# Score products of a Mamba2 block on 64 lanes instead of a zero-padded 128

## The chip, the cores and the metric

One core of one Trainium2 chip runs the whole program. The metric is the device time of one execution in microseconds (us). The engines are PE (TensorE matmul; PEld is its weight load), DVE (VectorE), ACT (ScalarE), POOL (GpSimd) and SP (SyncE, which here issues all transfers).

## What is computed

The input is x, 8 sequences of 512 tokens with 256 channels, in float32. A layer norm is followed by two Mamba2 scans, one forward in time (d = 0) and one reversed (d = 1), and the sum of both goes back onto x; then comes a second layer norm and a linear layer with a low-rank correction. The scan of one direction is:

```python
def step(h, inp):
    dA_t, dt_t, B_t, C_t, x_t = inp
    dBx = jnp.einsum('bh,bn,bhp->bhpn', dt_t, B_t, x_t)
    h = dA_t[:, :, None, None] * h + dBx
    y = jnp.einsum('bn,bhpn->bhp', C_t, h)
    return (h, y)
```

B and C have 64 values (n) per token, shared by the 8 heads (h).

## The kernel before, in words

A sequence is cut into 4 chunks of 128 tokens. Within a chunk the scan is written as products of matrices: the scores G = B Cᵀ of the chunk (128 x 128, contracted over the 64 values of n), masked to the times that may see each other, multiplied head by head with decays, and then with the inputs x. Between chunks a state of 64 x 64 per head is carried on.

The tile `bcm` holds B of direction d on lanes 0 to 63 and C on lanes 64 to 127, for all 512 tokens. A product contracts over lanes, so B and C must stand on the same lanes. For that, `copy_c` (L293) has SP send three copies of C for each sequence and direction: to the lower and to the upper half of `cc`, and to the lower half of `cz`. The upper half of `cz` is set to zero once, by `zeros` (L1291) on DVE. `scores` (L551) then does four products (one per chunk) on all 128 lanes: the stationary operand is the whole of `bcm`, the moving one `cz`, whose zeros cancel the lanes of C. They fill the PSUM tile `gm`, which DVE masks (`scores` of DVE, L1428) and uses in `weights` (L1436). `cc` is read by POOL (`decayed_c`, L1913), which scales it by decays for the carried state.

The order of work on each engine is written out by hand: a start, a loop of six turns and an unrolled seventh, and an end. Each turn holds one `reversed_scan` (direction 1 of sequence b) and one `forward_scan` (direction 0 of sequence b + 1), in which the projections of the next direction and the mixing, norm and feed-forward steps of the last sequence stand between the scan's own steps. On PE, `scores` stands in three surroundings:

- `forward_scan` (7 times): `x_tokens` 0 (L548), `scores`, `x_tokens` 1 and 2 (L548), then a projection (L488 to L490).
- `reversed_scan` (7 times): `norm_transposed` (L472), `scores`, `state` 0 and 1 (L568), then a projection.
- once at the start (`first_scan`, between two `x_tokens`) and once at the end (`last_scan`, between `x_tokens` and `state`).

`x_tokens`, `norm_transposed` and `norm2_transposed` (L681) are transposes of 128 x 128. Other products use part of the array: `state` and `intra` (L581) fill 64 of its columns, `inter` (L599) 64 of its rows and 64 of its columns, and one product of the start (`fold` with n = 8, L463) 32 of its rows.

A helper, `alone(eng)` (L240), adds to a semaphore that nobody reads; the waits ahead of it are then held by that instruction. It stands ahead of `inter`, of `s_transposed` and of some other steps.

Of the kernel before, what the change touches and what calls it, by code (L numbers as in the profile page):

```python
# [26 lines left out]
P = 128  # L27
NB, T, D = 8, 512, 256
DI, NS, NH, HP = 512, 64, 8, 64
KW = 4  # L30
DPROJ = 2 * DI + 2 * NS + NH
Q = 128
# [42 lines left out]
def build(nc, x, consts, selcol, win, convw, convb, dtb, alog, dskip, normw, woutT, wo, bo, ffT, ffb, vrT, cT, out):  # L75
    with ExitStack() as ctx:
        def sb(name, shape, dt=F32):
            return ctx.enter_context(nc.sbuf_tensor(name, shape, dt))

        def sem(name):  # L80
            return ctx.enter_context(nc.semaphore(name))
# [57 lines left out]
        xs = sb("xs", [P, 2, KI, T])  # L139
        bcm = sb("bcm", [P, 2, T])  # L140
        cc = sb("cc", [P, 2, T])
        cz = sb("cz", [P, T])
        sz = sb("sz", [P, 2, KI, T])
        xdt = sb("xdt", [P, NC, DI])
        xw = sb("xw", [P, NC - 1, DI])
# [26 lines left out]
        def banks(name, n):  # L172
            return [ctx.enter_context(nc.psum_tensor(f"{name}{i}", [P, T], F32)) for i in range(n)]

        pj, py, mi = banks("pj", 3), banks("py", 2), banks("mi", 2)
        gm, = banks("gm", 1)
# [46 lines left out]
        cc_loaded = [sem("cc_loaded_f"), sem("cc_loaded_b")]  # L223
# [13 lines left out]
        def alone(eng):  # L237


            eng.sem_inc(passed, 1)  # L240
# [5 lines left out]
        def _(sp):  # L246
# [45 lines left out]

            def copy_c(b, d):  # L293
                sp.wait_ge(bc_ready, 2 * b + d + 1)
                for dst in (cc[0:NS, d, :], cc[NS:P, d, :], cz[0:NS, :]):
                    sp.dma_start(dst, bcm[NS:P, d, :]).then_inc(cc_loaded[d], 16)

            def put_rows(phase, it, b, d):
# [146 lines left out]
        def _(pe):  # L445
# [103 lines left out]
                mm.then_inc(full, 1)  # L549

            def scores(phase, it, b, d):  # L551
                pe.wait_ge(cc_loaded[d], 48 * (b + 1))
                pe.wait_ge(m_ready, 2 + NH * (2 * b + d))
                for c in range(NC):
                    mm = pe.matmul(gm[:, Q * c:Q * c + Q], bcm[:, d, Q * c:Q * c + Q], cz[:, Q * c:Q * c + Q],  # L555
                                   start=True, stop=True)
                mm.then_inc(gm_full, 1)

# [715 lines left out]
        def _(dve):  # L1274
# [13 lines left out]
                dve.memset(dtb_sb[:], 0.0)  # L1288
                dve.memset(halves[:], -0.5).then_inc(setup_done, 1)

            def zeros():  # L1291
                dve.memset(cz[NS:P, :], 0.0).then_inc(setup_done, 1)

            def split_low(d, g, k):
                dve.wait_ge(w_hi_ready[d][g], k + 1)
                dve.tensor_tensor(w_lo[:, d, k, WIN[g]], raw_w[d][k][:, WIN[g]], w_hi[:, d, k, WIN[g]].bitcast(F32),
                                  ALU.subtract).then_inc(w_lo_ready[d][g], 1)

            def split_dt_low():
                dve.wait_ge(wdt_hi_ready, 1)  # L1300
                dve.tensor_tensor(wdt_both[:, :, 2 * NH:4 * NH], wdt[:, :, 0:2 * NH], wdt_both[:, :, 0:2 * NH].bitcast(F32),
                                  ALU.subtract).then_inc(wdt_lo_ready, 1)
                dve.wait_ge(a_exp, 1)
                dve.tensor_scalar(abc[:], arow[:].unsqueeze(1).broadcast_to([P, NC, 2 * NH]), -1.0, None,
                                  ALU.mult)
# [5 lines left out]
            def norm1_bn(b, c):  # L1311
                if isinstance(b, int) and b == 0:
                    dve.wait_ge(x_first[c], 16)
                else:
                    dve.wait_ge(x_loaded, 16 * b)
                dve.bn_stats(st1[:, c, :], xin[:, c, :]).then_inc(ln1_stats, 1)

            def norm1_aggr(b, c):
                dve.wait_ge(ln1_stats, NC * b + c + 1)
                alone(dve)  # L1320
                dve.bn_aggr(mv1[:, c, :], st1[:, c, :]).then_inc(ln1_mv, 1)

            def norm_low(phase, it, b, k):
                ps, free = misc(phase, it, f"a{k}")
                dve.wait_ge(xnt_hi_ready, KD * b + k + 1)
                dve.tensor_tensor(xnt_lo[:, k, :], ps[:], xnt_hi[:, k, :].bitcast(F32), ALU.subtract).then_inc(free, 1)  # L1326

            def soft_in(phase, it):
                ps, free = misc(phase, it, "dtt")
                parts = ps[:, 0:4 * NCH].rearrange("p (c l n) -> p c n l", c=NC, l=2)  # L1330
                dve.tensor_reduce(v[:], parts, mybir.AxisListType.X, ALU.add).then_inc(free, 1)

            def soft_abs(phase, it):
                bank, used = misc_use(phase, it, "dtt")
                dve.wait_ge(mi_free[bank], used + 2)
                dve.scalar_tensor_tensor(na[:], v[:], -1.0, v[:], ALU.mult, ALU.min).then_inc(na_ready, 1)

            def soft_one(b):
                dve.wait_ge(e_ready, b + 1)
                dve.tensor_scalar(u1[:], e[:], 1.0, None, ALU.add).then_inc(u_ready, 1)  # L1340

            def soft_du(b):
                dve.wait_ge(u_ready, b + 1)
                dve.tensor_scalar(du[:], u1[:], -1.0, None, ALU.add).then_inc(du_ready, 1)

            def soft_dd(b):
                dve.wait_ge(du_ready, b + 1)
                dve.scalar_tensor_tensor(dd[:], du[:], 0.0, du[:], ALU.is_equal, ALU.add).then_inc(dd_ready, 1)

            def soft_rq(b):  # L1350
                dve.wait_ge(dd_ready, b + 1)
                dve.reciprocal(rq[:], dd[:]).then_inc(rq_ready, 1)

            def soft_ratio(b):
                dve.wait_ge(ln_ready, b + 1)
                dve.wait_ge(rq_ready, b + 1)
                dve.tensor_tensor(r1[:], lnu[:], rq[:], ALU.mult).then_inc(r1_ready, 1)

            def soft_fill(b):
                dve.wait_ge(r1_ready, b + 1)  # L1360
                dve.scalar_tensor_tensor(r2[:], du[:], 0.0, r1[:], ALU.is_equal, ALU.add).then_inc(r2_ready, 1)
# [37 lines left out]
            def conv(b, d, t, s):  # L1399

                u = 2 * b + d
                bank, used = pj_use(b, d, t)
                to = slice(s, T) if d == 0 else slice(0, T - s)
                of = slice(0, T - s) if d == 0 else slice(s, T)
                if s == 1:
                    dve.wait_ge(conv_first, NCONV * u + t + 1)
                else:
                    dve.wait_ge(conv_step[s - 1], NCONV * u + t + 1)
                i = dve.scalar_tensor_tensor(xc[:, t, to], pj[bank][:, of], cw[:, d, t, KW - 1 - s:KW - s],  # L1409
                                             xc[:, t, to], ALU.mult, ALU.add)  # L1410
                i.then_inc(pj_free[bank] if s == KW - 1 else conv_step[s], 1)
# [364 lines left out]
            def opening():  # L1776
                norm1_bn(0, 0)
                norm1_bn(0, 1)
                norm1_bn(0, 2)
                norm1_bn(0, 3)  # L1780
                norm1_aggr(0, 0)
                norm1_aggr(0, 1)
                norm1_aggr(0, 2)
                norm1_aggr(0, 3)
                split_low(0, 0, 0)
                norm_low("start", 0, 0, 0)
                split_low(0, 0, 1)
                norm_low("start", 0, 0, 1)
                split_dt_low()
                conv(0, 0, 0, 1)  # L1790
                soft_in("start", 0)
                soft_abs("start", 0)
                conv(0, 0, 1, 1)
                soft_one(0)
                conv(0, 0, 0, 2)
                soft_du(0)
                conv(0, 0, 1, 2)
                soft_dd(0)
                conv(0, 0, 0, 3)
                soft_rq(0)  # L1800
                split_low(0, 1, 0)
                conv(0, 0, 1, 3)
                conv(0, 0, 2, 1)
                conv(0, 0, 2, 2)
                soft_ratio(0)
                conv(0, 0, 2, 3)
                soft_fill(0)
                soft_log1p(0)
                dt_value(0, 0)
                dt_decay(0, 0)  # L1810
                split_low(0, 1, 1)
                conv(0, 0, 3, 1)
                split_low(1, 0, 0)
                dt_floor(0, 0)
                conv(0, 0, 4, 1)
                conv(0, 0, 3, 2)
                s_copy("start", 0, 0)
                conv(0, 0, 4, 2)
                zeros()
                s_neg("start", 0, 0)  # L1820
                conv(0, 0, 3, 3)
                s_rest("start", 0, 0)
                conv(0, 0, 4, 3)
                split_low(1, 0, 1)
                split_low(1, 1, 0)
                fold_ffn()
                split_low(1, 1, 1)

            setup()
            opening()  # L1830
            dve.wait_ge(f_loaded, 16 * 8)
            first_scan()
# [315 lines left out]
```

## Time and profile before

| | |
|---|---|
| median of 3 runs | 633.09 us (632.95 to 633.33) |
| the profiled execution | 633.48 us, of which its span 631.6 us |
| PE busy | 598.1 us (95%) |
| ACT busy | 551.9 us (87%) |
| DVE busy | 477.6 us (76%) |
| POOL busy | 349.4 us (55%) |
| transfers | 70.71 MB, mean 112 GB/s |

The span is the time between the first and the last instruction that the profiler saw; the execution's time has some 1.9 us more around it. A matmul's busy time is a model: products overlap in the array, so the distance from one start to the next says what a product costs, and not its own duration. A float32 product is recorded as two passes, so the four products of `scores` are eight.

### The profile page before, as it was taken

The page shows a single profiled execution, that of the slowest core. Times are in us where ns is not written, and L with a number is a line of the kernel's source. Part 1 is how long each engine was busy: PE and PEld are TensorE (multiplying, and loading weights), DVE is VectorE, ACT ScalarE, POOL GpSimd, SP SyncE. Part 2 cuts the span into 40 slices and gives each one's busy share as a digit, 9 for nine tenths or more (in the row PEclk, how much of TensorE's full clock was granted, in tenths as well). Part 3 has the DMA queues.
Part 4 walks back from the last instruction along what each step waited for, and adds up shares of the span by engine and source line. Part 5 has one row for each costly group of instructions (what it writes and reads, how often), then busy time and mean ns, then how long its engine had stood idle before and what let it go on. Part 6 is the DMA issues. An engine that isn't in the chain of part 4 may idle for free.

```text
span 631.6 us, 14046 instructions
## 1 busy us (share of the span) xinstructions
PE 598.1 (95%) x4380; PEld 472.2 (75%) x4380; DVE 477.6 (76%) x1007; ACT 551.9 (87%) x1236; POOL 349.4 (55%) x367
## 2 busy tenths in 40 slices
PE   1997999999999999999999999999999999999896
PEld 1675678877888777877788777877778778787674
DVE  3679677985979779786879869796788869687453
ACT  3699999979998999979999899989999799988932
POOL 1015746577464854757375764748446673748713
PEclk9999999999999999999999999999999999999896
DMA  7533703327260541507232361505424171515400
GB/s 220 149 127 117 238 22 117 88 75 204 57 179 5 163 146 50 160 11 259 64 122 63 111 198 25 185 1 186 122 77 133 50 226 27 149 38 145 135 1 33
DMA packets 43545, 70.71 MB, mean 112 GB/s; under 512 B 8000, under 2 KB 30592, under 8 KB 43520
## 3 DMA queue, kind: packets, MB, share of 16 engines
q1 hardware_dynamic: 43520, 70.40, 37.2%
q8 instruction: 13, 0.21, 0.2%
q14 instruction: 12, 0.10, 0.0%
HBM read 59.37 MB, written 4.72 MB: 101 GB/s over the span
## 4 chain that ended last, share of the span: by engine, by line
PE 82%; DVE 5%; ACT 4%; POOL 3%; issue 2%; DMA 1%; SPq 1%; POOLq 0%; DVEq 0%
PE mi L622 18%; PE pj L488 10%; PE pj L490 9%; PE pj L489 9%; PE py L581 8%; PE py L599 4%; PE mi L688 4%; PE mi L568 4%; PE mi L548 3%; PE gm L555 2%; PE mi L608 2%; PE mi L681 2%; DVE xdt L1421 2%; ACT bs L969 1%; PE mi L472 1%
## 5 line engine op out<-in xcount | busy, mean ns | idle before, releaser
L1409 DVE SCALAR_TENSOR_TENSOR xc<-pj,cw,xc 128x510 f32<-128x510 f32 (+2 forms) x240 | 173.9, 738 | 13.7 <-ACT xc L936 12.8
L969 ACT ACTIVATE bs<-bs,s_all 128x128 f32<-128x128 f32 x512 | 161.1, 388 | 0.0
L488 PE MATMUL pj<-xnt_hi,w_hi 128*128 128x512 f32 x288 | 122.0, 424 | 4.1 <-DVE xnt_lo L1326 3.4
L1928 POOL TENSOR_TENSOR yg<-yg,sz 128x512 f32<-128x512 f32 x60 | 76.7, 1284 | 86.0 <-DVE yg L1455 85.5
L490 PE MATMUL pj<-xnt_hi,w_lo 128*128 128x512 f32 x288 | 114.5, 398 | 0.0
L622 PE MATMUL mi<-wc,yg 128*128 128x256 f32 x480 | 114.2, 389 | 0.3 <-DVE ss L1468 0.3
L489 PE MATMUL pj<-xnt_lo,w_hi 128*128 128x512 f32 x288 | 114.4, 397 | 0.0
L622 PEld LDWEIGHTS mi<-wc,yg 128*128 128x128 f32 x480 | 89.4, 191 | 16.1 <-issue 4.7
L1436 DVE TENSOR_TENSOR bs<-bs,gm 128x512 f32<-128x512 f32 x128 | 85.1, 680 | 10.6 <-ACT bs L975 10.6
L936 ACT ACTIVATE xc<-pj,cb,cw 128x512 f32<-128x512 f32 x80 | 60.7, 767 | 31.9 <-PE pj L490 31.7
L975 ACT ACTIVATE bs<-bs 128x512 f32<-128x512 f32 x128 | 78.6, 622 | 1.5
L1421 DVE TENSOR_TENSOR xdt<-mi,dt 128x512 f32<-128x512 f32 x64 | 43.3, 686 | 42.6 <-PE mi L548 42.1
L1907 POOL TENSOR_TENSOR xw<-xdt,w_end 128x512 f32<-128x512 f32 x48 | 49.2, 1045 | 46.1 <-ACT w_end L954 42.7
L488 PEld LDWEIGHTS pj<-xnt_hi,w_hi 128*128 128x128 f32 x288 | 54.7, 190 | 26.6 <-issue 10.1
L1936 POOL TENSOR_TENSOR sqsum<-sqsum,sq 128x512 f32<-128x512 f32 x45 | 57.8, 1285 | 29.1 <-ACT sq L989 28.3
L581 PE MATMUL py<-bs,xdt 128*64 128x128 f32 x1024 | 69.4, 278 | 0.7 <-DVE bs L1436 0.5
L581 PEld LDWEIGHTS py<-bs,xdt 128*64 128x64 f32 x1024 | 56.2, 137 | 16.9 <-issue 8.1
L1913 POOL TENSOR_TENSOR es<-cc,es 128x384 f32<-128x384 f32 x64 | 64.2, 1009 | 4.0 <-DMA es<-rows_dram 3.9
L490 PEld LDWEIGHTS pj<-xnt_hi,w_lo 128*128 128x128 f32 x288 | 54.7, 190 | 12.8
L489 PEld LDWEIGHTS pj<-xnt_lo,w_hi 128*128 128x128 f32 x288 | 54.9, 191 | 10.0
L1455 DVE SCALAR_TENSOR_TENSOR yg<-xs,dsk,py 128x512 f32<-128x512 f32 x64 | 46.6, 738 | 4.7 <-PE py L599 4.7
L548 PE MATMUL mi<-cst,xs 128*128 128x128 f32 x256 | 38.4, 278 | 1.7 <-ACT xs L945 0.3
(150 smaller groups left out, 968.2 us busy)
## 6 DMA issues: line engine op xcount, KB each, us to landing
bs<-rows_dram SPq DMA_DIRECT2D x64, 512.0 KB, 5.0
es<-rows_dram SPq DMA_DIRECT2D x128, 96.0 KB, 4.1
cc<-bcm SPq DMA_DIRECT2D x32, 128.0 KB, 2.5
xres<-in_x SPq DMA_DIRECT2D x8, 512.0 KB, 3.9
out<-ot SPq DMA_DIRECT2D x32, 128.0 KB, 1.9
xin<-in_x SPq DMA_DIRECT2D x7, 512.0 KB, 4.4
cz<-bcm SPq DMA_DIRECT2D x16, 128.0 KB, 3.1
rows_dram<-s_rows SPq DMA_DIRECT2D x128, 4.0 KB
```

The costliest lines, as they stand in the source:

```text
L488: pe.matmul(ps[:], hi(k), xnt_hi[:, k, :], start=(k == 0), stop=False)
L489: pe.matmul(ps[:], hi(k), xnt_lo[:, k, :], start=False, stop=False)
L490: mm = pe.matmul(ps[:], lo(k), xnt_hi[:, k, :], start=False, stop=(k == KD - 1))
L581: pe.matmul(py[bank][HP * half:HP * half + HP, Q * c:Q * c + Q], xdt[:, c, HP * h:HP * h + HP], bs[:, h, Q * c:Q * c + Q], start=(c == 0), ...
L622: mm = pe.matmul(ps[:, D * i:D * i + D], yg[:, d, t, Q * c:Q * c + Q], wc[:, d, t, :], start=(t == 0), stop=(t == KI - 1))
L936: nc.scalar.activation(xc[:, t, :], pj[bank][:], ACT.Identity, bias=cb[:, d, t:t + 1], scale=cw[:, d, t, KW - 1:KW]).then_inc(conv_first, 1)
L969: i = nc.scalar.activation(bs[:, h, Q * c:Q * c + Q], bs[:, h, Q * c:Q * c + Q], ACT.Relu, bias=s_all[:, d, 0, c, h:h + 1], scale=-1.0)
L975: nc.scalar.activation(bs[:, h, :], bs[:, h, :], ACT.Exp, scale=-1.0).then_inc(decayed, 1)
L1409: i = dve.scalar_tensor_tensor(xc[:, t, to], pj[bank][:, of], cw[:, d, t, KW - 1 - s:KW - s], xc[:, t, to], ALU.mult, ALU.add)
L1436: dve.tensor_tensor(bs[:, h, :], bs[:, h, :], gm[:], ALU.mult).then_inc(m_ready, 1)
L1913: pool.tensor_tensor(es[:, p, LATER[d]], cc[:, d, LATER[d]], es[:, p, LATER[d]], ALU.mult).then_inc(c2_ready, 1)
L1928: pool.tensor_tensor(yg[:, d, p, :], yg[:, d, p, :], sz[:, d, p, :], ALU.mult).then_inc(yg_ready, 1)
```

## The change

`cz`, its zeroing and its transfer go. The scores are products of the 64 lanes of B with the copy of C on these lanes, which is in `cc` already. The wait for the copies counts two transfers per sequence in place of three, and `alone` now stands ahead of the products.

```diff
-        cz = sb("cz", [P, T])
...
             def copy_c(b, d):
                 sp.wait_ge(bc_ready, 2 * b + d + 1)
-                for dst in (cc[0:NS, d, :], cc[NS:P, d, :], cz[0:NS, :]):
+                for dst in (cc[0:NS, d, :], cc[NS:P, d, :]):
                     sp.dma_start(dst, bcm[NS:P, d, :]).then_inc(cc_loaded[d], 16)
...
             def scores(phase, it, b, d):
-                pe.wait_ge(cc_loaded[d], 48 * (b + 1))
+                pe.wait_ge(cc_loaded[d], 32 * (b + 1))
                 pe.wait_ge(m_ready, 2 + NH * (2 * b + d))
+                alone(pe)
                 for c in range(NC):
-                    mm = pe.matmul(gm[:, Q * c:Q * c + Q], bcm[:, d, Q * c:Q * c + Q], cz[:, Q * c:Q * c + Q],
+                    mm = pe.matmul(gm[:, Q * c:Q * c + Q], bcm[0:NS, d, Q * c:Q * c + Q], cc[0:NS, d, Q * c:Q * c + Q],
                                    start=True, stop=True)
                 mm.then_inc(gm_full, 1)
...
-            def zeros():
-                dve.memset(cz[NS:P, :], 0.0).then_inc(setup_done, 1)
...
                 conv(0, 0, 4, 2)
-                zeros()
                 s_neg("start", 0, 0)
```

No instruction changes its place on any engine.

## Rows read from the trace of the kernel before

In the timelines the columns are: start in us, time from the first start to the last end in us, engine, line, operation, output and inputs, rows*columns of the array that are used (on PE), sizes, number of instructions, and in brackets the engine's idle time before, with what ended it.

**Rows 1.** The page: busy time by engine, and the chain that ended last, by engine.
```profile
PE 598.1 (95%) x4380; PEld 472.2 (75%) x4380; DVE 477.6 (76%) x1007; ACT 551.9 (87%) x1236; POOL 349.4 (55%) x367
...
PE 82%; DVE 5%; ACT 4%; POOL 3%; issue 2%; DMA 1%; SPq 1%; POOLq 0%; DVEq 0%
```

**Rows 2.** Waits of PE from 149.12 to 222.23, one turn: total us, times, longest.
```profile
PE mi L681 <- ACT xn L1003: 0.3, 1, 0.3
PE mi L518 <- issue: 0.2, 1, 0.2
```

**Rows 3.** Timeline of PE around the scores of one forward scan.
```profile
181.38 0.60 PE L548 MATMUL mi<-cst,xs 128*128 128x128 f32 x4
181.82 1.06 PE L555 MATMUL gm<-cz,bcm 128*128 128x128 f32 x8
182.71 1.04 PE L548 MATMUL mi<-cst,xs 128*128 128x128 f32 x8
```

**Rows 4.** Timeline of PE later in that scan, with steps on 64 columns or rows.
```profile
205.65 0.44 PE L681 MATMUL mi<-cst,xn 128*128 128x128 f32 x2 [0.27 <-ACT xn L1003]
206.02 1.09 PE L581 MATMUL py<-bs,xdt 128*64 128x128 f32 x16
207.04 0.44 PE L681 MATMUL mi<-cst,xn 128*128 128x128 f32 x2
207.32 1.89 PE L688 MATMUL mi<-wff,xn2t 128*128 128x256 f32 x8
209.04 0.38 PE L681 MATMUL mi<-cst,xn 128*128 128x128 f32 x2
209.36 0.89 PE L599 MATMUL py<-es,hst 64*64 64x128 f32 x24
```

**Rows 5.** Timeline of PE in the start, narrow windows around the 32-row product (L463).
```profile
36.73 0.59 PE L459 MATMUL mi<-bs 128*128 128x256 f32 x2
...
37.26 1.13 PE L463 MATMUL mi<-bs 32*128 32x256 f32 x4
...
37.58 0.37 PE L463 MATMUL mi<-bs 32*128 32x256 f32 x1
...
37.79 0.37 PE L463 MATMUL mi<-bs 32*128 32x256 f32 x1
...
38.31 0.50 PE L488 MATMUL pj<-xnt_hi,w_hi 128*128 128x512 f32 x1
```

**Rows 6.** Timelines of DVE and ACT, the norm of that forward scan.
```profile
201.01 0.48 DVE L1476 SCALAR_TENSOR_TENSOR xres<-mi,rms,xres 128x256 f32<-128x256 f32 x1 [0.60 <-PE mi L622]
...
204.99 0.60 ACT L1003 ACTIVATE xn<-xres,shift,rstd 128x256 f32<-128x256 f32 x1 [0.17 <-POOL shift L1888]
```

**Rows 7.** Timelines of PE, PEld and DVE around the scores of one reversed scan.
```profile
149.12 1.06 PE L555 MATMUL gm<-cz,bcm 128*128 128x128 f32 x8
...
150.15 0.20 PEld L568 LDWEIGHTS mi<-xw,btok 128*64 128x64 f32 x4 [0.17 <-DVE xnt_lo L1326]
150.81 0.23 PEld L568 LDWEIGHTS mi<-xw,btok 128*64 128x64 f32 x4 [0.46 <-issue]
...
149.40 1.29 DVE L1326 TENSOR_TENSOR xnt_lo<-mi,xnt_hi 128x512 fp32r<-128x512 f32 x2 [0.83 <-ACT xnt_hi L904]
```

**Rows 8.** Timeline of PE after the scores of the first and of the last scan.
```profile
50.05 0.41 PE L526 MATMUL mi<-al,cst 128*128 128x32 f32 x2 [0.41 <-DVE al L1379]
...
58.28 0.65 PE L568 MATMUL mi<-xw,btok 128*64 128x256 f32 x4 [1.72 <-ACT s_rows L922]
...
590.15 0.65 PE L568 MATMUL mi<-xw,btok 128*64 128x256 f32 x4 [1.21 <-DVE hst L1446]
```

**Rows 9.** Instructions that touch cz: duration ns min/median/max, first and last start; the transfers' landing.
```profile
L296 SPq DMA_DIRECT2D cz<-bcm x16: 596/597/609, 29.2 to 577.3; - x16
L1292 DVE MEMSET cz<- x1: 485/485/485, 35.3 to 35.3; 64x512 f32 x1
...
DMA to landing us min/median/max: 2.4/3.1/5.7
```

## Prediction

> **What bounds the kernel now.** I read the page first: PE is busy for 598.1 us of the span of 631.6 us, and 82% of the chain that ended last is PE's own work [rows 1]. ACT comes second at 87%, so the next question is whether PE waits for it. The waits of PE over one turn of the loop (149.12 to 222.23, 73.11 us) hold two entries of 0.3 and 0.2 us [rows 2]: in the steady state PE has about 0.5 us of idle time in 73. A change of a tenth of a microsecond in PE's pace is therefore a change of the kernel's, unless it falls right ahead of one of these waits. Neither wait is for a transfer.
>
> Next, the pace. Around the scores of a forward scan the starts on PE are 181.38 for four transposes, 181.82 for eight passes of the scores, 182.71 for what follows [rows 3]. That is 0.44 / 4 = 0.11 us per pass of a transpose and 0.89 / 8 = 0.111 us per pass of the scores, with nothing lost at either border. The 128 lanes, half of them zeros, are free of any seam.
>
> Later in the same scan the array is cut differently, and there are seams [rows 4]. Two transposes at 0.11 should take 0.22 us to the next start. Ahead of the product on 64 rows and 64 columns (L599) they take 209.36 - 209.04 = 0.32: 0.10 is lost going in. Just after a product on 64 columns (L581) they take 207.32 - 207.04 = 0.28: 0.06 more, since the first weights are loaded while no product runs.
>
> **The change, part by part.**
>
> *What it removes.* Sixteen transfers to cz: SP spends 0.597 us on issuing each, and they land in 3.1 us [rows 9]. No wait of PE in a turn is for a transfer [rows 2], so I cost the shorter queue at nothing, between 0 and the 0.5 us per turn that PE waits at all. The memset of 0.485 us on DVE at 35.3 [rows 9] lies in the start; PE waits there later for DVE and for ACT anyway (0.41 and 1.72 us) [rows 8]. I cost it at nothing too; at most it gives its 0.485 us.
>
> *What stays.* The same eight passes per call, each with 128 columns of weights and 128 columns streamed, only on 64 rows. The row count should not change the pace: inside the product on 32 rows, passes of 256 columns start 37.79 - 37.58 = 0.21 us apart [rows 5], and on the full array (eight passes from 207.32 to 209.04) 0.215 us [rows 4]. The Trainium skill, "TensorEngine Tiling (Array Packing)", section "Theoretical Speedup", gives up to twofold for a contraction of 64 lanes or fewer, which it has from tiles that run side by side; by that factor the scores would lose 0.44 us a call, and no run here shows it for one tile alone. All four products of a call are on lanes 0 to 63, one tile, so the sum goes by the row: no gain.
>
> *What it adds: two seams.* The trace has no product on 64 rows and 128 columns. Its nearest row is L463, 32 rows and 128 columns [rows 5]. Going in: the two full passes before it take 37.26 - 36.73 = 0.53 against 2 x 0.215 = 0.43, so 0.10, the same as at L599. First load inside: its first pass takes 37.58 - 37.26 = 0.32 against 0.215, so 0.10. Coming out: its last two passes take 38.31 - 37.79 = 0.52 against 0.43, so 0.09. First load afterwards: 0.06, if transposes follow [rows 4]. One visit between transposes costs 0.10 + 0.10 + 0.09 + 0.06 = **0.35 us**. Its bounds: 0.19 if both first loads are hidden, and nothing if a change of rows alone leaves no seam; a gain is excluded by the equal pace.
>
> *The added instruction.* `alone` holds the wait for `m_ready`, which the first weight load held before. Behind it on PE stand the products themselves. Ahead of L599 stands the same instruction, ahead of L581 none, and the seams are alike: 0.10 with it; without it 206.02 - 205.65 = 0.37, less 0.22 and less 0.06 for the first load after the idle time, is 0.09 [rows 4]. Nothing, then.
>
> *Forward scans, 7 times.* Both seams are new, 0.35 us each. Does a later wait take it back? The one wait that follows is at L681, 0.27 us for ACT's norm [rows 4]. That norm hangs on PE: DVE stood idle for 0.60 us until PE's mixing product was done (201.01), and ACT's scaling was 0.17 us idle until POOL had its factors (204.99) [rows 6]. If PE comes later, so does this whole chain, and the wait stays as long. 7 x 0.35 = **2.45 us**.
>
> *Reversed scans, 7 times.* `state` on 64 columns follows, so the seam coming out is paid already, and only 0.10 + 0.10 = 0.20 is new. The first load of `state` comes at 150.15, 0.14 after the scores' last slot (149.12 + 0.89 = 150.01): 0.09 of seam and 0.05 of waiting for DVE. It would now come 0.15 later. The second `state` loads at 150.81, since DVE's second subtraction ends at 149.40 + 1.29 = 150.69 [rows 7]; the first needs only two passes of 0.215 and a first load of 0.06 as above, to 150.64. So 0.17 us of waiting stand behind the 0.15, and DVE's subtractions do not depend on the scores. Cost 0 here, with 0.02 to spare; if that cover is gone, 7 x 0.15 = 1.05 us.
>
> *Start and end.* After the scores of the first scan PE waits 0.41 and later 1.72 us, after those of the last scan 1.21 us [rows 8]; each is more than 0.35. Nothing.
>
> *Sum.* 2.45 us. The profiled execution took 633.48 us (span 631.6 and 1.9 around it), 0.39 above the median of 633.09. In its terms 635.9 us; against the median **635.5 us**, 0.39% slower.
>
> **The rivals.**
>
> *A, not slower: the seam is swallowed at L681.* If ACT's norm came when it does now, whatever PE does, the wait of 0.27 would shrink with each delay, and a turn would lose 0.35 - 0.27 = 0.08: 7 x 0.08 = 0.6 us, 633.7 us. It decides if the chain DVE, POOL, ACT has more slack than the 0.60 and 0.17 us of idle time suggest. For it: ACT is at 87%. Against it: those two idle times end with PE's and POOL's work [rows 6]. To the same side belongs that a change of rows alone leaves no seam: 633.1 us. Against that, L463 changes rows alone and shows one [rows 5].
>
> *B, much slower: each load inside the 64 rows stands alone.* Then all seven further passes of a call also cost the 0.10 us that the first one does, 0.74 a call: 5.1 us in the forward scans, and 7 x (0.74 + 0.15 - 0.17) = 5.0 us in the reversed ones, 645.6 us. Against it: only the first pass of L463 was long, the next was 0.21 [rows 5]. For it: that pass streams 256 columns, long enough to hide a load that 128 might not. The Trainium skill, "TensorE: Matmul & The Clock Gate", section "The mechanism" of its Part 3, has weights loaded beside a running product only where the row groups differ; by that rule B would hold. The trace contradicts it in the full array: the scores' loads and products share all rows and still pass every 0.111 us [rows 3].
>
> *C: half the rows, half the time.* Passes of 0.055 us save 0.44 a call and give 0.35 back. In the reversed scans PE would wait for DVE instead [rows 7]; in the forward ones 7 x 0.09 = 0.6 us are gained: 632.5 us, no measurable change. Against it is the equal pace on 32 rows.
>
> *D, faster: the queue.* SP loses 16 x 0.597 = 9.6 us of issuing. If that removed both of PE's waits, 7 x 0.5 = 3.5 us, and there were no seam, 629.6 us. Against it: neither wait names a transfer [rows 2].
>
> **How the numbers follow.** The forecast has 0.75; A has 0.13 (0.08 for the swallowing, 0.05 for no seam), B 0.06, C 0.03, D 0.03. The likeliest case by itself reaches from 634.4 us (0.19 per visit) to 636.6 us (the reversed cover gone). The range of 633.4 to 636.8 us adds the swallowed seam and leaves out no seam, B, C and D, 0.17 in all. A measurement of this kernel can tell some 0.2%, 1.3 us, from no change. Slower by more: the forecast and B, 0.81. Within it: A and C, 0.16. Faster: D, 0.03.
>
> **What would show it.** In the profile after: eight passes of the scores still 0.11 us apart; from the transposes' last start to the scores' first 0.20 us in place of 0.11, and the first of them some 0.21 long; the transposes after them starting 0.20 later than the last pass; a forward scan 0.35 us longer; the second `state` of a reversed scan as late after the transposes as now; turns of 73.45 us in place of 73.1. Wrong it would be if a turn keeps 73.1 us (A), if the passes are 0.2 apart (B), or if a wait shorter than before stands at L681.

## The result, and the profile after

The changed kernel takes 635.99 us (median of 20 executions, 632.88 to 639.17) against 632.77 us for the kernel before (median of 20, 630.98 to 635.86). The ratio is 1.0048, 95% interval 1.0031 to 1.0064: slower by half a per cent, 2.0 to 4.1 us. The profiled execution took 635.25 us, with a span of 633.5.

The page, busy time by engine and the chain that ended last:

```profile
PE 602.2 (95%) x4380; PEld 473.5 (75%) x4380; DVE 477.1 (75%) x1006; ACT 552.9 (87%) x1236; POOL 349.6 (55%) x367
...
PE 84%; DVE 5%; ACT 4%; POOL 2%; issue 2%; SPq 1%; DMA 1%; POOLq 0%; DVEq 0%
```

Against [rows 1], PE has 4.1 us more of busy time for the same 4380 passes, and a larger share of the chain. DVE lost its one memset; PEld's busy time rose by 1.3 us, and nothing else moved by more than 1.0.

The timeline of PE around the scores of a forward scan, which answers to [rows 3] (`x_tokens` is now L547, the projection L487):

```profile
181.71 0.60 PE L547 MATMUL mi<-cst,xs 128*128 128x128 f32 x4
182.24 1.16 PE L555 MATMUL gm<-cc,bcm 64*128 64x128 f32 x8
183.33 1.09 PE L547 MATMUL mi<-cst,xs 128*128 128x128 f32 x8
184.18 0.47 PE L487 MATMUL pj<-xnt_hi,w_hi 128*128 128x512 f32 x1
```

Read the starts alone. From the first transposes to the scores: 182.24 - 181.71 = 0.53 us, where it was 0.44. From the scores to the next transposes: 1.09, where it was 0.89. From those to the projection: 0.85, where the same eight passes took 183.51 - 182.71 = 0.80 before; the start of that projection is a line that [rows 3] lacks:

```profile
183.51 0.47 PE L488 MATMUL pj<-xnt_hi,w_hi 128*128 128x512 f32 x1
```

That is 0.09 + 0.20 + 0.05, or 0.34 to 0.35 us per forward scan.

Where the 0.20 lies shows in the form of the passes. All 128 passes of the scores, the kernel before first, then the changed one (duration in ns: lowest, median, highest):

```profile
L555 PE MATMUL gm<-cz,bcm x128: 275/275/275, 48.1 to 588.7; 128*128 128x128 f32 x128
```

```profile
L555 PE MATMUL gm<-cc,bcm x128: 272/272/374, 47.3 to 591.2; 64*128 64x128 f32 x128
```

The median fell by 3 ns of 275, and the highest rose by 0.10 us: that is the first pass of each visit (16 of the 128). A duration is a model, so here are starts of this visit, from narrow windows: the second and third pass, then the eighth.

```profile
182.45 0.38 PE L555 MATMUL gm<-cc,bcm 64*128 64x128 f32 x2
...
183.12 0.27 PE L555 MATMUL gm<-cc,bcm 64*128 64x128 f32 x1
```

From the second pass to the eighth there are six steps in 183.12 - 182.45 = 0.67 us, 0.11 each: half the rows is not half the time. The first step takes 182.45 - 182.24 = 0.21, so 0.10 is lost there, and the transposes come 183.33 - 183.12 = 0.21 after the last pass, so another 0.10 is lost coming out.

Around the scores of a reversed scan, PE, PEld and DVE, answering to [rows 7]:

```profile
149.53 1.16 PE L555 MATMUL gm<-cc,bcm 64*128 64x128 f32 x8
...
149.53 0.96 PEld L555 LDWEIGHTS gm<-cc,bcm 64*128 64x128 f32 x8 [0.17 <-issue]
150.61 0.20 PEld L568 LDWEIGHTS mi<-xw,btok 128*64 128x64 f32 x4
151.13 0.23 PEld L568 LDWEIGHTS mi<-xw,btok 128*64 128x64 f32 x4 [0.32 <-issue]
...
149.72 1.29 DVE L1323 TENSOR_TENSOR xnt_lo<-mi,xnt_hi 128x512 fp32r<-128x512 f32 x2 [0.84 <-ACT xnt_hi L904]
```

In the kernel before, the loads of the same scores ran ahead of their products:

```profile
149.01 0.97 PEld L555 LDWEIGHTS gm<-cz,bcm 128*128 128x128 f32 x8
```

There the first load began 0.11 us ahead of the first pass (149.12). Now both begin at 149.53, after 0.17 us in which no weights were loaded: that is the first load that nothing hides.

The first `state` now loads with no wait for DVE. The second still comes 0.12 us after DVE's second subtraction (149.72 + 1.29 = 151.01, load at 151.13), as before (150.69 and 150.81): the later scores are swallowed there.

One turn, from one reversed scan's scores to the next, can be read as the distance of two such starts: 222.99 - 149.53 = 73.46 us, where it was 222.23 - 149.12 = 73.11. The waits of PE in that turn, answering to [rows 2], are the same two:

```profile
PE mi L681 <- ACT xn L1003: 0.3, 1, 0.3
PE mi L517 <- issue: 0.2, 1, 0.2
```

### The profile page after: what moved, and what is told of

It is laid out like the page before. It is cut to its first block, busy times and chain, and to the rows that moved or that the text cites. A ratio compares the mean times of both kernels' runs of the same rounds, so it can differ in the third digit from the quotient of the medians.

```text
span 633.5 us, 14041 instructions
## 1 busy us (share of the span) xinstructions
PE 602.2 (95%) x4380; PEld 473.5 (75%) x4380; DVE 477.1 (75%) x1006; ACT 552.9 (87%) x1236; POOL 349.6 (55%) x367
## 4 chain that ended last, share of the span: by engine, by line
PE 84%; DVE 5%; ACT 4%; POOL 2%; issue 2%; SPq 1%; DMA 1%; POOLq 0%; DVEq 0%
PE mi L622 17%; PE pj L487 11%; PE pj L489 9%; PE pj L488 9%; PE py L581 9%; PE py L599 4%; PE mi L688 4%; PE mi L568 4%; PE mi L547 4%; PE gm L555 3%; PE mi L608 2%; DVE xdt L1418 2%; PE mi L681 2%; PE mi L471 1%; POOL rstd L1852 1%
## 5 line engine op out<-in xcount | busy, mean ns | idle before, releaser
L487 PE MATMUL pj<-xnt_hi,w_hi 128*128 128x512 f32 x288 | 122.2, 424 | 4.0 <-DVE xnt_lo L1323 3.2
L1418 DVE TENSOR_TENSOR xdt<-mi,dt 128x512 f32<-128x512 f32 x64 | 43.3, 687 | 42.2 <-PE mi L547 41.7
L487 PEld LDWEIGHTS pj<-xnt_hi,w_hi 128*128 128x128 f32 x288 | 54.6, 190 | 26.5 <-issue 10.1
L547 PE MATMUL mi<-cst,xs 128*128 128x128 f32 x256 | 38.9, 280 | 1.7 <-ACT xs L945 0.3
```

The source lines that it names most:

```text
L487: pe.matmul(ps[:], hi(k), xnt_hi[:, k, :], start=(k == 0), stop=False)
L547: mm = pe.transpose(ps[:, P * t:P * t + P], xs[:, d, t, Q * c:Q * c + Q], ident)
```

## The experiments

The theory is **seams**: a visit to the 64 rows between full-width steps costs PE 0.35 us, and in a reversed scan nothing, as DVE is waited for there anyway. The rivals are the **waiting instruction** (`alone`), the **queue** (fewer transfers, no memset), and a cost **per call**. The meter is the length of a turn, the mean over the six from the first to the last reversed scan's scores of the loop: of each kernel one trace is kept, and the six turns in it agree within 0.05 us, while whole executions of one and the same kernel differ by 5 to 6 us. Each ratio is to executions of the kernel before that were timed beside it (17 to 23 of them, against 6 to 20).

| kernel | turn, us | ratio to the kernel before (95%) |
|---|---|---|
| before | 73.10 | 1 |
| changed | 73.46 | 1.0048 (1.0031 to 1.0064) |
| 64 lanes, cz kept | 73.43 | 1.0063 (1.0042 to 1.0085) |
| 128 lanes, cz given up | 73.10 | 0.9992 (0.9976 to 1.0007) |
| changed, without `alone` | 73.43 | one execution |
| 64 lanes in forward scans only | 73.43 | 1.0036 (1.0022 to 1.0051) |
| 64 lanes in reversed scans only | 73.10 | 1.0017 (0.9999 to 1.0035) |
| two visits, second behind `x_tokens` 1 | 73.84 | one execution |
| the same on 128 lanes | 73.46 | one execution |
| two visits, first ahead of `x_tokens` 0 | 73.77 | one execution |
| the same on 128 lanes | 73.23 | one execution |
| 64 lanes but for the first scan | 73.42 | 1.0047 (1.0030 to 1.0065) |
| 64 lanes in the first scan only | 73.10 | 1.0004 (0.9990 to 1.0018) |

**The lanes alone, the transfers kept.**

```diff
-pe.wait_ge(cc_loaded[d], 32 * (b + 1))
+pe.wait_ge(cc_loaded[d], 48 * (b + 1))
...
-for dst in (cc[0:NS, d, :], cc[NS:P, d, :]):
+for dst in (cc[0:NS, d, :], cc[NS:P, d, :], cz[0:NS, :]):
...
```

> The scores on 64 lanes as in the changed kernel, but the transfers to cz, its memset and the count of three transfers are kept. Seams (each visit to the 64 rows costs PE 0.35 us in a forward scan, nothing in a reversed one): turns of 73.46 us as in the changed kernel, time 0.4% over the kernel before. Queue (the shorter queue of SP or the missing memset gives or takes time): turns differ from 73.46 by over 0.05 us.

Turns of 73.43 us: the lanes alone make 0.33 of the 0.36, and giving back 16 transfers and a memset changes a turn by 0.03 us at most, within the 0.05 that was set. The ratio of 1.0063 is higher than the turns explain; see the last section.

**The transfers alone, on full lanes.**

```diff
-mm = pe.matmul(..., bcm[0:NS, d, Q * c:Q * c + Q], cc[0:NS, d, Q * c:Q * c + Q],
+mm = pe.matmul(..., bcm[:, d, Q * c:Q * c + Q], cc[:, d, Q * c:Q * c + Q],
```

> cz, its memset and its transfer are gone as in the changed kernel, but the products run on all 128 lanes, B and C against the two halves of cc, so that C times C is added to the scores; alone is kept. Seams: no seam, turns of 73.11 us as before, time within 0.2% of the kernel before. Queue: turns away from 73.11 by over 0.05 us. Waiting instruction (alone ahead of the products costs PE time): turns above 73.11, by up to 0.35 us.

Turns of 73.10 us, as before. In its timeline there is no seam, though `alone` stands ahead of the products:

```profile
181.14 0.60 PE L547 MATMUL mi<-cst,xs 128*128 128x128 f32 x4
181.58 1.06 PE L555 MATMUL gm<-cc,bcm 128*128 128x128 f32 x8
182.47 0.71 PE L547 MATMUL mi<-cst,xs 128*128 128x128 f32 x5
```

0.44 and 0.89 us again: the queue and the waiting instruction both fall out, and the removed traffic is worth nothing that can be measured.

**Without the waiting instruction.**

```diff
 pe.wait_ge(m_ready, 2 + NH * (2 * b + d))
-alone(pe)
 for c in range(NC):
```

> The changed kernel without alone ahead of the products; the first weight load holds the wait again. Seams: turns of 73.46 us, the gap from the last transpose to the first pass 0.20 us, all as with it. Waiting instruction: a gap near 0.11 us and shorter turns.

```profile
182.48 0.60 PE L547 MATMUL mi<-cst,xs 128*128 128x128 f32 x4
183.01 1.16 PE L554 MATMUL gm<-cc,bcm 64*128 64x128 f32 x8
184.09 1.09 PE L547 MATMUL mi<-cst,xs 128*128 128x128 f32 x8
```

0.53 and 1.08 us with the instruction gone, turns of 73.43: it costs at most 0.03 us a turn.

**Only the forward scans, and only the reversed ones.** The products run on 64 lanes in one direction and, by `cz`, on 128 in the other; all transfers stay. The edit for the forward scans (the other run has `d == 1`):

```diff
+if d == 0:
+    alone(pe)
+lanes, right = (slice(0, NS), cc[:, d]) if d == 0 else (slice(0, P), cz)
 for c in range(NC):
-    mm = pe.matmul(..., bcm[:, d, Q * c:Q * c + Q], cz[:, Q * c:Q * c + Q],
+    mm = pe.matmul(..., bcm[lanes, d, Q * c:Q * c + Q], right[lanes, Q * c:Q * c + Q],
```

> 64 lanes in the forward scans alone; the reversed ones multiply by cz on 128 lanes as before, and all transfers are kept. Seams, reversed ones hidden behind DVE's subtraction: turns of 73.46 us, as with both. If half of the loss comes from the reversed scans: turns of about 73.3 us.

> 64 lanes in the reversed scans alone; the forward ones multiply by cz on 128 lanes as before, and all transfers are kept. Seams, hidden: the passes after the transposes come 0.20 us later, yet the second state starts as long after the transposes as before, turns of 73.11 us, time within 0.2% of the kernel before. Not hidden: turns of 73.26 to 73.31 us.

Forward only, a turn is 73.43 us; reversed only, it is 73.10. The whole loss in the loop is the forward scans'. That the reversed visits do have their seam, and lose it again, shows in PEld of the run with reversed scans only (scores L558, `state` L571):

```profile
149.79 0.96 PEld L558 LDWEIGHTS gm<-cc,bcm 64*128 64x128 f32 x8 [0.17 <-issue]
150.88 0.20 PEld L571 LDWEIGHTS mi<-xw,btok 128*64 128x64 f32 x4
151.39 0.23 PEld L571 LDWEIGHTS mi<-xw,btok 128*64 128x64 f32 x4 [0.32 <-issue]
```

No weights are loaded for 0.17 us ahead of the scores, and the first `state` follows 1.09 us after them, where it was 150.15 - 149.12 = 1.03 [rows 7]; the second follows after 1.60 where it was 1.69, so the 0.09 of the seam going in is given back in full. The whole time of this kernel can't be told from no change at 1.0017 (0.9999 to 1.0035); what the ratio has above 1 is not in the turns.

**Two visits instead of one.** The first try put the second half of the products behind `x_tokens` 1, which also delays the mask on DVE, so it was run on 128 lanes too. For both tries `scores` takes a list of chunks, and its waits, and in the changed kernel `alone`, run once per visit; only the semaphore at the end (`gm_full`) stays one per scan.

```diff
 x_tokens(phase, it, b, 0, 0)
-scores(phase, it, b, 0)
+scores(phase, it, b, 0, (0, 1))
 x_tokens(phase, it, b, 0, 1)
+scores(phase, it, b, 0, (2, 3))
 x_tokens(phase, it, b, 0, 2)
```

> The changed kernel with the four products of a forward scan in two visits of two, x_tokens 1 between them. Seams: one visit more per turn, 0.35 us more, turns of 73.81 us. If the loss of the change comes from something that happens once per call (the wait, the semaphore at the end) or from DVE's later mask: turns of 73.46 to 73.6 us.

> The kernel before (128 lanes, cz) with the four products of a forward scan in two visits of two, x_tokens 1 between them: the same order as the run with two visits on 64 lanes, without its seams. Seams: turns of 73.11 us. If the later mask on DVE costs anything, turns above that, and that much has to be taken off the two visits on 64 lanes.

73.84 us hits the expected 73.81, but by its control it shows nothing: on 128 lanes the same order already costs 0.36 a turn, with no change of rows at all. The 0.38 that two visits have over this is not two prices; taken by itself it would speak for one price per call. The order costs time of its own, so the pair is inconclusive.

The second try puts the first half ahead of `x_tokens` 0, so that the last product stays where it was.

```diff
+scores(phase, it, b, 0, (0, 1))
 x_tokens(phase, it, b, 0, 0)
-scores(phase, it, b, 0)
+scores(phase, it, b, 0, (2, 3))
 x_tokens(phase, it, b, 0, 1)
```

> The changed kernel with the four products of a forward scan in two visits of two, the first one ahead of x_tokens 0, the second behind it, so that the last product comes where it came. Seams: 0.35 us over its control on 128 lanes for each of two visits, 0.70 us; if the control keeps 73.1 us, turns of 73.8. If the cost is one per call: 0.35 us over the control.

> The control of the run before: the kernel before, on 128 lanes with cz, in the same order. No seam: turns of 73.11 us, or a little over if DVE, which gets x_tokens 0 later by 0.45 us, holds PE up.

On 64 lanes (`x_tokens` L547), then on 128 (L548):

```profile
181.34 0.60 PE L538 MATMUL mi<-cst,bcm 128*128 128x128 f32 x4
181.86 0.71 PE L555 MATMUL gm<-cc,bcm 64*128 64x128 f32 x4
182.50 0.66 PE L547 MATMUL mi<-cst,xs 128*128 128x128 f32 x4
183.09 0.71 PE L555 MATMUL gm<-cc,bcm 64*128 64x128 f32 x4
183.73 1.09 PE L547 MATMUL mi<-cst,xs 128*128 128x128 f32 x8
184.57 0.47 PE L487 MATMUL pj<-xnt_hi,w_hi 128*128 128x512 f32 x1
```

```profile
181.52 0.60 PE L539 MATMUL mi<-cst,bcm 128*128 128x128 f32 x4
181.96 0.61 PE L555 MATMUL gm<-cz,bcm 128*128 128x128 f32 x4
182.40 0.60 PE L548 MATMUL mi<-cst,xs 128*128 128x128 f32 x4
182.84 0.61 PE L555 MATMUL gm<-cz,bcm 128*128 128x128 f32 x4
183.29 1.16 PE L548 MATMUL mi<-cst,xs 128*128 128x128 f32 x8
184.20 0.48 PE L488 MATMUL pj<-xnt_hi,w_hi 128*128 128x512 f32 x1
```

By the turns the two differ by 0.54: the expected 0.70 is missed, and so is the 0.35 of a cost per call. The rows decide. On 64 lanes each of the two visits shows the same losses: 0.52 and 0.59 us from the transposes ahead of it (0.44 on 128 lanes), and 0.64 from its first pass to the next transposes (0.44 and 0.45). So each visit is paid, not each call; that `alone` runs twice here doesn't explain it, as it cost nothing on full lanes.

The same steps take 184.57 - 181.34 = 3.23 us on 64 lanes. On 128 they take 2.68, of which 0.91 for the last eight transposes against 0.80 in the kernel before, so the control has a pause of 0.11 of its own; without it 2.57, and the difference of 0.66 is two visits at 0.33. The run on 64 lanes has no such pause (0.84 for the same eight); that its seams swallow it fits the missed 0.70, but was not tested.

**The first scan.** 64 lanes everywhere but in the first scan, and only in it. These two were made because the ratios of some runs lie above what the turns give; the idea was that the slower first scan lets TensorE's clock fall.

```diff
+if phase != "start":
+    alone(pe)
+lanes, right = (slice(0, NS), cc[:, d]) if phase != "start" else (slice(0, P), cz)
...
```

> 64 lanes everywhere but in the first scan, which multiplies by cz on 128 lanes; all transfers kept. Seams alone: turns of 73.45 us, and the time over the kernel before is the 2.4 us of the turns, 0.37%. Clock (the changed kernel loses a further 0.9 us on average because TensorE's clock falls to half for a few us in the start of some executions, its first scan being slower): no execution with a mean granted clock of 0.987 or less.

> 64 lanes in the first scan alone; all the others multiply by cz on 128 lanes, all transfers kept. Seams alone: covered by PE's later waits, turns of 73.11 us, time within 0.1% of the kernel before. Clock: some executions with a mean granted clock of 0.987, 1 to 2 us longer than the others; 0.1 to 0.2% slower in the median.

The turns come out as seams say, and the first scan alone costs nothing that can be measured. What the idea about the clock forecast fails on both: with the first scan on 128 lanes, 3 of 6 executions had a mean granted clock of 0.987, and with it on 64 lanes none of 12. But a mean doesn't say where the clock fell. The kept trace of the kernel with the first scan on 128 lanes is one of the 0.987, and its clock holds in the start; it falls later, in the end (last section). So these two runs show that a low mean doesn't need a narrow first scan; what makes the clock fall in the start they leave open.

## Why the prediction was right

- **The bound.** That a tenth of a microsecond on PE's pace is one on the kernel's held in the loop: PE's waits in a turn are the same two, and the turn grew by 0.35 us with the forward seam.
- **The price of a visit**, 0.35 us from the seams of other products [rows 4, 5], was measured as 0.34 to 0.35 by the rows and 0.33 to 0.36 by the turns, and its parts as expected: 0.09 going in (0.10), 0.10 for the first load, 0.10 coming out (0.09), 0.05 for the load after (0.06). A product on 32 rows and one on 64 rows and 64 columns were good stand-ins for one on 64 rows.
- **What stays.** Passes of 0.11 us on half the rows: rivals B (loads standing alone) and C (half the time) fall. The first pass alone is 0.10 longer. The Trainium skill, "TensorE: Matmul & The Clock Gate", section "The mechanism" of its Part 3, gives a second condition beside the one put under B: a load also goes ahead when it targets the background weight buffer. The 0.11 us contradicts the first condition taken alone; which buffer a load used, no row shows. The Trainium skill's factor of two for small contractions ("TensorEngine Tiling (Array Packing)", "Theoretical Speedup") does not come about with one tile at a time; no run here put two side by side.
- **The added instruction and the queue**, both costed at nothing, were shown to be so by the runs without `alone` and on full lanes. Rival D falls with them.
- **Reversed scans**, cost 0 by DVE's subtraction: shown by the run with reversed scans alone. The margin was thin, as stated: by the forecast's terms the first `state` ends at 150.61 + 0.43 + 0.06 = 151.10, and the second loads at 151.13.
- **Rival A**, the wait at L681 swallowing the seam, falls: that wait is 0.3 us as before, so ACT's norm came later with PE.
- **The sum.** 7 x 0.35 = 2.45 us in the turns, predicted 0.39%. Measured is 0.48% with an interval that holds 0.39. The medians differ by 3.2 us, 0.8 more than the sum, and the prediction has no term for what varies in the start and the end. That 635.5 lies so near to 635.99 is in part luck: it counts from 633.09, and the median of 20 executions of the kernel before is 632.77. The last section says what of the rest is open.

A nearer stand-in for the 64 rows was overlooked. L463 in the start is not the only product on 32 rows: L518 stands in every turn. In the kernel before:

```profile
156.98 0.40 PE L518 MATMUL mi<-cst,ot 32*128 32x32 f32 x4 [0.17 <-issue]
...
157.16 0.22 PE L518 MATMUL mi<-cst,ot 32*128 32x32 f32 x1
157.31 0.27 PE L608 MATMUL mi<-cst,sqsum 128*128 128x1 f32 x1
```

Its passes are 0.06 us apart (0.18 for three steps), and the full-width product comes 0.15 after the last of them: 0.09 is lost coming out, inside the loop. One of the two waits of [rows 2] stands ahead of it, and the profile names nothing that ended it.

## What to carry to other kernels

Before cutting a product down to the lanes that carry data, look at what stands beside it on TensorE. Zero lanes were free in a full-width stream here, while each visit to half of the rows cost two seams and two first loads, 0.35 us, and the passes themselves got no shorter. If a narrow step must be, put it ahead of a wait that is there anyway, as in the reversed scans, where the next step is narrow too; and run the control of an experiment that moves steps, since the move can cost as much as what it is to show.

## What the runs showed besides

Executions of one kernel differ by 5 to 6 us here. Of each kernel one trace is kept, 13 in all, and they tell where such a difference can lie: kernels with the same turns of 73.10 us have spans of 629.0 to 632.1. The first scores of the loop start at 75.3 to 76.9 us, and what follows the start of the last scan's scores takes 41.5 to 45.1 us. The latter goes with TensorE's granted clock in its first part. From 590 to 602 us, for the control with two visits behind `x_tokens` 1, the changed kernel and the kernel with 64 lanes but for the first scan (columns: window, its length, busy us and instructions of PE, PEld, DVE, ACT, POOL, granted clock, DMA share, GB/s):

```profile
590.00:602.00 12.00, 10.46 (x101) 7.98 (x101) 5.54 (x12) 11.82 (x35) 8.68 (x11) 1.00 0.45 141
```

```profile
590.00:602.00 12.00, 10.54 (x70) 7.77 (x70) 5.45 (x11) 11.72 (x34) 8.50 (x11) 0.86 0.41 118
```

```profile
590.00:602.00 12.00, 10.79 (x56) 7.77 (x54) 4.90 (x10) 11.09 (x33) 7.89 (x10) 0.72 0.35 107
```

Three traces have 1.00 there, and the end takes 41.5 to 41.7 us; eight have 0.86 and take 42.6 to 43.7; two have 0.72 or 0.73 and take 44.8 and 45.1. No experiment set the clock, so this is a relation and not a cause shown.

The clock can fall in the start too. Stretches of it, before the change, after it, and with 64 lanes but for the first scan:

```profile
54.00:58.00 4.00, 2.04 (x22) 1.08 (x20) 3.74 (x7) 4.00 (x12) 3.90 (x7) 1.00 0.00 0
58.00:62.00 4.00, 3.72 (x45) 2.64 (x49) 4.00 (x8) 4.00 (x13) 2.98 (x3) 1.00 0.10 33
```

```profile
54.00:58.00 4.00, 1.70 (x23) 1.12 (x21) 3.73 (x7) 4.00 (x12) 4.00 (x7) 1.00 0.00 0
58.00:62.00 4.00, 4.00 (x24) 2.89 (x22) 4.00 (x8) 4.00 (x12) 2.03 (x1) 0.59 0.23 76
```

```profile
54.00:58.00 4.00, 1.73 (x22) 1.09 (x23) 3.75 (x7) 4.00 (x12) 4.00 (x6) 1.00 0.00 0
58.00:62.00 4.00, 4.00 (x51) 2.73 (x51) 4.00 (x8) 4.00 (x13) 2.60 (x2) 1.00 0.15 50
```

In all three, PE is busy for about half of the time from 54 to 58 (2.04, 1.70 and 1.73 of 4 us). In the changed kernel's trace the granted clock then falls, to 0.59 on average from 58 to 62, which is most of that stretch at 1.2 GHz; in the other two it stays at 2.4. The turns run at 1.00 in all traces. A fall in the start is in 3 of the 7 traces with the first scan on 64 lanes and in none of the 6 with it on 128: too few to say that the first scan makes it or doesn't. Nor is its price seen: the loop's first scores start at 76.1 to 76.9 us in these three and at 75.3 to 76.7 in the other ten.

A mean granted clock of 0.987 or less was seen in 11 of 20 executions of the changed kernel (spans of 633.4 to 635.9 us, against 631.0 to 631.7 in the three with 0.995; the three longest, 636.4 to 637.4, had 0.989, so the mean doesn't explain all), and in 23 of 46 over the four kernels with forward scans on 64 lanes, in 4 of 12 with reversed scans alone, but in 1 of 59 executions of the kernel before whose clock was listed, and in none of 24 of the two with 128 lanes or with 64 in the first scan only. Of the four kept traces with 0.987, three have one fall more in the start and one has a longer fall in the end. That may well be part of the 0.8 us by which the measured medians differ more than the turns do (3.2 against 2.4), but no run shows it. Why the clock falls more often with narrow forward scans stays open.
